# Edge schedules, weight splits in pieces and a new order in a pipelined attention and feed-forward kernel

### Which function is being tuned?

```python
def _L0_xattn_ref(x, c, Wq, bq, Wk, bk, Wv, bv, Wo, bo):
    ...
    q = jnp.einsum('oc,bct->bot', Wq, x) + bq[None, :, None]
    k = jnp.einsum('oc,bct->bot', Wk, c) + bk[None, :, None]
    v = jnp.einsum('oc,bct->bot', Wv, c) + bv[None, :, None]
    q = _rope(_split_heads(q))
    k = _rope(_split_heads(k))
    v = _split_heads(v)
    scale = 1.0 / math.sqrt(K_CH)
    scores = jnp.einsum('bhtc,bhsc->bhts', q, k) * scale
    p_attn = jax.nn.softmax(scores, axis=-1)
    out = jnp.einsum('bhts,bhsc->bhtc', p_attn, v)
    b, _, t, _ = out.shape
    out = out.transpose(0, 1, 3, 2).reshape(b, CHANNELS, t)
    return jnp.einsum('oc,bct->bot', Wo, out) + bo[None, :, None]

def _L0_ffn_ref(x, W_fc, W_proj):
    ...
    h = jnp.square(jax.nn.relu(jnp.einsum('bsd,fd->bsf', x, W_fc)))
    y = jnp.einsum('bsf,df->bsd', h, W_proj)

    def step(mem, _):
        reset = jax.lax.stop_gradient(spike_fn(mem - THRESHOLD))
        mem_new = BETA * mem + y - reset * THRESHOLD
        spk = spike_fn(mem_new - THRESHOLD)
        return (mem_new, spk)
    mem0 = jnp.zeros_like(y)
    _, spks = jax.lax.scan(step, mem0, None, length=NUM_STEPS)
    return jnp.sum(spks, axis=0) / NUM_STEPS
x = x + jnp.tanh(g_xattn[0]) * _L0_xattn_ref(_layernorm(x, axis=-1), ctx_1024, ...)
x = x + jnp.tanh(g_ffn[0]) * _L0_ffn_ref(_layernorm(x, axis=-1), L0_ffn_W_fc, L0_ffn_W_proj)
```

### What does the change do?

The table of slots is another one. The first four and the last four units get shifts of their own against it (FIRST and LAST), and `place` and `due` apply them. The centring of the first feed-forward weights, their means and the splits of both weights become steps of the table: the high parts are made by ScalarE and the low parts by GpSimd, in eight pieces each. The unsplit first weights lie in the storage of x2 and fo and no longer in that of probs. The rows of ones are written by four transfers from a small tile instead of four fills. The fixed waits at the ends of iterations -1, 0 and 1 become waits of the steps that need them, and the waits for the banks ga and gb are taken from the step that held the bank before, whichever that is in the program's order. FIRST and LAST are cut to four lines each here.

```diff
+def take(eng, held, sem, value):
+
+    if held:
+        wait(eng, *held)
+    held[:] = sem, value
+
 SLOTS = 64
 SCHEDULE = {
-    "q": [46], "k": [47], "v": [47], "max": [69, 72, 76, 79, 87, 91, 100, 107], "turn_max": [107],
-    "score": [65, 70, 74, 78, 84, 90, 91, 96], "v_product": [76, 88, 101, 103], "wo": [107],
-    "turn": [51], "fc": [59, 63, 69, 72], "proj": [83, 90, 107, 109, 111, 117, 117, 117],
-    "q_out": [13], "k_out": [15], "v_out": [17], "ctx_high": [72], "xn_high": [71],
-    "exp": [24, 29, 37, 37, 38, 43, 54, 58], "u_out": [45, 68], "xh": [17],
-    "relu": [20, 28, 57, 63], "square": [21, 28, 67, 74], "high": [23, 38, 67, 75], "y_out": [18],
-    "ctx_low": [54], "rs1": [31], "scaled": [14], "rope": [28], "gated": [43], "x2": [71],
-    "low": [29, 30, 63, 63], "stats1": [52], "norm1": [61], "xn_low": [70], "turned": [16, 17],
-    "take_max": [26, 30, 34, 36, 43, 56, 58, 65], "max_parts": [73], "recip": [18], "stats2": [9],
-    "inverse2": [59], "xl": [16], "count": [19, 26, 29, 33, 37, 46], "load_x": [27],
-    "load_ctx": [46], "load_residual": [23], "stack": [56], "stack_max": [61], "move_sums": [6],
-    "move_v": [12], "put_sums": [22], "spread_sums": [43], "store": [53], "high_qk": [37],
-    "low_qk": [30],
+    "q": [33], "k": [41], "v": [37], "max": [48, 51, 55, 58, 62, 73, 86, 92], "turn_max": [97],
+    "score": [47, 49, 52, 55, 59, 60, 67, 75], "v_product": [55, 63, 86, 86], "wo": [90],
+    "turn": [41], "fc": [45, 45, 52, 59], "proj": [70, 83, 84, 96, 99, 108, 108, 113], "q_out": [2],
+    "k_out": [9], "v_out": [4], "ctx_high": [56], "xn_high": [52],
+    "exp": [16, 19, 23, 30, 34, 38, 41, 47], "u_out": [45, 64], "xh": [11],
+    "relu": [14, 18, 42, 47], "square": [16, 25, 57, 63], "high": [22, 37, 59, 65], "y_out": [25],
+    "ctx_low": [63], "rs1": [46], "scaled": [16], "rope": [22], "gated": [61], "x2": [70],
+    "low": [34, 53, 73, 77], "stats1": [46], "norm1": [56], "xn_low": [63], "turned": [25, 28],
+    "take_max": [27, 34, 40, 45, 48, 52, 61, 71], "max_parts": [76], "recip": [36], "stats2": [80],
+    "inverse2": [83], "xl": [19], "count": [40, 42, 47, 48, 55, 57], "load_x": [13],
+    "load_ctx": [33], "load_residual": [102], "stack": [51], "stack_max": [53], "move_sums": [10],
+    "move_v": [10], "put_sums": [28], "spread_sums": [36], "store": [56], "high_qk": [31],
+    "low_qk": [39], "means": [148], "centre": [41, 44],
+    "weight_high": [61, 62, 64, 78, 88, 91, 91, 105],
+    "weight_low": [26, 32, 32, 50, 53, 53, 54, 60],
 }
-
-    slot = SCHEDULE[step][n]
-    u = at(ahead - slot // SLOTS)
-    return u if slot % SLOTS == s and u.exists() else None
+EDGE = 4
+FIRST = {
+    "q": (31, -25, -31, 3), "k": (0, -34, -10, -7), "v": (-21, 3, 6, -3), "max": (-31, -1, 0, 0),
+    "turn_max": (-22, 13, 11, 0), "score": (0, 0, 2, 0), "wo": (-5, 0, 1, 0), "turn": (0, 1, 2, 3),
+    "q_out": (23, -8, -7, 0), "k_out": (-3, -18, 1, -3), "v_out": (0, 11, 7, 3),
+    "ctx_high": (-5, -13, -13, -19), "xn_high": (31, -5, 0, 0), "exp": (2, 4, 2, 0),
...
+}
+LAST = {
+    "q": (0, -2, 0, 1), "v": (-3, 2, 3, -15), "turn_max": (1, 6, -1, 0), "score": (0, 0, 0, 1),
+    "v_product": (0, 0, 1, -2), "wo": (-10, 4, -6, -3), "turn": (0, -7, -10, -10),
+    "fc": (0, 0, -4, 0), "proj": (0, -10, -9, 5), "q_out": (0, -6, 2, 1), "k_out": (-1, 4, -2, 0),
+    "v_out": (2, 0, 0, 0), "ctx_high": (1, -6, -8, -7), "xn_high": (11, -3, 0, 2),
...
+}
+
+def place(k, ahead, step, n):
+
+    slot = (k - ahead) * SLOTS + SCHEDULE[step][n]
+    if k < EDGE and step in FIRST:
+        slot += FIRST[step][k]
+    if k >= UNITS - EDGE and step in LAST:
+        slot += LAST[step][k - UNITS + EDGE]
+    return slot
+
 def due(i, s, ahead, step, n=0):
+
+    k = i + ahead - SCHEDULE[step][n] // SLOTS
+    for k in (k, *range(EDGE), *range(UNITS - EDGE, UNITS)):
+        if 0 <= k < UNITS and place(k, ahead, step, n) == i * SLOTS + s:
+            return Unit(k)
+    return None
...
         fence = sb("fence", [1, 1])
+        ones = sb("ones", [32, T], F32R)
         xa, xr = two("xa", [128, NB, T]), two("xr", [128, NB, T])
-        x2, fo = two("x2", [128, NB, T]), two("fo", [128, NB, T])
+        rows = sb("rows", [128, 4, NB, T])
+        x2, fo = [rows[:, 0, :, :], rows[:, 1, :, :]], [rows[:, 2, :, :], rows[:, 3, :, :]]
+
+        wfc_sb = rows[:, :, :, :].rearrange("p a b t -> p (a b t)").rearrange("p (n f) -> p n f", n=2)
         xn, ca = sb("xn", [128, NB, T]), two("ca", [128, NB, T])
...
-        wfc_sb = probs[:, 0:4, :, :].rearrange("p a n t -> p (a n t)").rearrange("p (n f) -> p n f", n=2)
         usb = sb("usb", [128, GROUPS, T])
...
                         sp.dma_start(dst[:, :], src).then_inc(s_w, 16)
-                    sp.dma_start(wfc_sb, wfc.rearrange("(n p) f -> p n f", p=128)).then_inc(s_ffn, 16)
-                    sp.dma_start(wproj_sb, wproj.rearrange("(n p) f -> p n f", p=128)).then_inc(s_ffn, 16)
-                    sp.wait_ge(s_const, 7)
+                    sp.wait_ge(s_const, 1)
+                    for p in range(2):
+                        for b in range(NB):
+                            first = HALF * b + KROWS
+                            sp.dma_start(stack[p][first:first + MROWS, :, 1, :].bitcast(F32),
+                                         ones[0:MROWS, :].unsqueeze(1).to_broadcast([MROWS, H, T]).bitcast(F32)
+                                         ).then_inc(s_fill, 16)
+                    sp.dma_start(wfc_sb, wfc.rearrange("(n p) f -> p n f", p=128)).then_inc(s_wfc, 16)
+                    sp.dma_start(wproj_sb, wproj.rearrange("(n p) f -> p n f", p=128)).then_inc(s_wproj, 16)
...
             pool.wait_ge(s_half, 2)
+            nc.gpsimd.memset(ones[:, :].bitcast(F32), 1.0).then_inc(s_const, 1)
+            pool.wait_ge(s_const, 1)
+            for p in range(2):
+                nc.gpsimd.memset(vp[p][:, :, :, D:2 * D], 1.0).then_inc(s_const, 1)
+            nc.gpsimd.memset(mean_sb[:, :], 1.0 / T).then_inc(s_const, 1)
+            pool.wait_ge(s_const, 4)
...
                 if i == -LEAD:
-                    for p in range(2):
-                        nc.gpsimd.memset(vp[p][:, :, :, D:2 * D], 1.0).then_inc(s_const, 1)
-                    nc.gpsimd.memset(mean_sb[:, :], 1.0 / T).then_inc(s_const, 1)
-                    for p in range(2):
-                        pool.wait_ge(s_const, 3 + NB * p)
-                        for b in range(NB):
-                            nc.gpsimd.memset(stack[p][HALF * b + 32:HALF * b + 64, :, 1, :].bitcast(F32), 1.0
-                                             ).then_inc(s_const, 1)
-                    pool.wait_ge(s_const, 7)
                     pool.wait_ge(s_w, 16 * 5)
...
+            def weight_low(n):
+                wait(pool, weight_hi, n + 1)
+                if n < 4:
+                    cols = slice(n % 2 * 512, n % 2 * 512 + 512)
+                    dst, src, high = (w[:, n // 2, cols] for w in (wfc_lo, wfc_sb, wfc_hi))
+                else:
+                    dst, src, high = (w[:, 2 * n - 8:2 * n - 6, :] for w in (wproj_lo, wproj_sb, wproj_hi))
+                nc.gpsimd.tensor_tensor(dst, src, high.bitcast(F32), ALU.subtract).then_inc(weight_lo, 1)
+
             def low_half(u, f):
...
                         low_qk(pool, nc.gpsimd, u)
+                    for n in range(8):
+                        if (u := due(i, s, 0, "weight_low", n)) and u.k == 0:
+                            weight_low(n)
                     if u := due(i, s, 3, "ctx_low"):
...
                     nc.scalar.activation(gate_f[:, :], gates[:, 1:2], ACT.Tanh).then_inc(s_gate, 1)
-                if i == -1:
-                    act.wait_ge(s_split, 2)
+
+            def weight_high(n):
+
+                if n < 4:
+                    wait(act, s_centred, n // 2 + 1)
+                    cols = slice(n % 2 * 512, n % 2 * 512 + 512)
+                    dst, src = wfc_hi[:, n // 2, cols], wfc_sb[:, n // 2, cols]
+                else:
+                    wait(act, s_wproj, 16)
+                    dst, src = wproj_hi[:, 2 * n - 8:2 * n - 6, :], wproj_sb[:, 2 * n - 8:2 * n - 6, :]
+                nc.scalar.activation(dst, src, ACT.Copy).then_inc(weight_hi, 1)
             def rectify(u, f):
+                if u.k == 0 and f == 0:
+                    wait(act, weight_lo, 8)
                 wait(act, fc_mm, u.count(FCH, f + 1))
...
                 for s in range(SLOTS):
+                    for n in range(8):
+                        if (u := due(i, s, 0, "weight_high", n)) and u.k == 0:
+                            weight_high(n)
                     if u := due(i, s, 3, "ctx_high"):
...
                                             ).then_inc(s_gscaled, 1)
-                if i == -1:
-                    dve.wait_ge(s_mean, 1)
-                    for n in range(2):
-                        nc.vector.tensor_tensor(wfc_sb[:, n, :], wfc_sb[:, n, :],
```

(148 more changed lines are left out.)

112 lines of the change are left out of this document (56 added, 56 removed).

### What did one profiled run look like?

The page is one execution under the profiler, slowest core; times in us unless marked ns, Lnnn a source line. Parts: engine busy times, 40 slices in busy tenths (PEclk is TensorE's granted clock), DMA queues, the critical chain, the costliest instruction groups (busy, mean ns, idle before and its releaser), DMA issues.

```text
span 1033.4 us, 21197 instructions
## 1 busy us (share of the span) xinstructions
PE 910.6 (88%) x7882; PEld 688.9 (67%) x7882; DVE 755.9 (73%) x1167; ACT 684.6 (66%) x995; POOL 550.7 (53%) x362
## 2 busy tenths in 40 slices
PE   1556799899999899999988999999998999999996
PEld 0333467677776577777766777777776777777776
DVE  4677558777777677777887777778777777876645
ACT  1134477677776666777777677767776677776674
POOL 4333355656565365566554556656655666663233
PEclk8656689999999799999999999999999999999999
DMA  4825555566666446666655566666665666665120
GB/s 144 127 44 86 93 99 105 100 121 121 112 111 105 94 92 116 117 100 114 122 106 101 106 115 111 109 108 122 116 114 98 113 115 126 113 108 95 41 57 31
DMA packets 123478, 106.72 MB, mean 103 GB/s; under 512 B 22000, under 2 KB 123120, under 8 KB 123376
## 3 DMA queue, kind: packets, MB, share of 16 engines
q1 hardware_dynamic: 123376, 105.37, 56.2%
HBM read 36.11 MB, written 8.91 MB: 44 GB/s over the span
## 4 chain that ended last, share of the span: by engine, by line
PE 74%; DVE 11%; ACT 5%; DMA 3%; issue 3%; SPq 3%; POOL 1%; DVEq 0%; ACTq 0%; POOLq 0%
PE y_bank L858 17%; PE u_bank L820 13%; PE score_banks L803 10%; PE max_banks L787 8%; PE ga L844 7%; PE gb L844 7%; DVE mx L626 4%; ACT probs L498 4%; PE ga L745 3%; DVE cnt L592 3%; PE ga L721 3%; PE ga L754 3%; PE gb L721 2%; PE ga L764 2%; DMA sums<-usb 1%
## 5 line engine op out<-in xcount | busy, mean ns | idle before, releaser
L626 DVE TENSOR_REDUCE mx<-max_banks 128x4 f32<-128x1024 f32 x256 | 313.2, 1223 | 100.4 <-PE max_banks L787 100.0
L498 ACT ACTIVATE probs<-score_banks 128x1024 f32<-128x1024 f32 x256 | 262.4, 1025 | 118.1 <-PE score_banks L803 109.1
L373 POOL TENSOR_TENSOR hid_lo<-hidden,hid_hi 128x512 fp32r<-128x512 f32 x128 | 175.7, 1381 | 96.7 <-ACT hid_hi L432 96.5
L803 PE MATMUL score_banks<-stack 50*128 50x256 f32 x1024 | 133.5, 341 | 44.6 <-ACT probs L498 40.6
L858 PE MATMUL y_bank<-wproj_hi,hid_hi 128*128 128x256 f32 x512 | 162.3, 317 | 0.4 <-POOL hid_lo L373 0.4
L820 PE MATMUL u_bank<-probs,vp 128*32 128x256 f32 x2048 | 151.7, 429 | 0.1
L787 PE MATMUL max_banks<-stack 48*128 48x256 f32 x1024 | 125.7, 326 | 29.4 <-DVE mx L626 28.5
L803 PEld LDWEIGHTS score_banks<-stack 50*128 50x128 f32 x1024 | 80.7, 195 | 99.2 <-ACT probs L498 73.3
L858 PE MATMUL y_bank<-wproj_hi,hid_lo 128*128 128x256 f32 x512 | 143.8, 281 | 0.0
L858 PE MATMUL y_bank<-wproj_lo,hid_hi 128*128 128x256 f32 x512 | 143.5, 280 | 0.0
L639 DVE TENSOR_TENSOR turned<-qk,sin_sb 32x1024 f32<-32x1024 f32 x64 | 100.3, 1567 | 35.9 <-ACT qk L450 25.3
(11 more groups left out here) (92 smaller groups left out, 1766.8 us busy)
## 6 DMA issues: line engine op xcount, KB each, us to landing
stack<-parts SPq DMA_DIRECT2D x192, 256.0 KB, 6.6
xa<-in_x SPq DMA_DIRECT2D x32, 256.0 KB, 3.0
ca<-in_ctx SPq DMA_DIRECT2D x32, 256.0 KB, 2.9
xr<-in_x SPq DMA_DIRECT2D x32, 256.0 KB, 2.8
oc<-usb SPq DMA_DIRECT2D x128, 64.0 KB, 2.5
rec<-scratch SPq DMA_DIRECT2D x128, 64.0 KB, 2.3
out<-fo SPq DMA_DIRECT2D x32, 256.0 KB, 2.1
stack<-mparts SPq DMA_DIRECT2D x128, 8.0 KB
```

The lines of the kernel that those rows point to most:

```text
L373: nc.gpsimd.tensor_tensor(hid_lo[:, f, :, :], hid[f % 2], hid_hi[:, f, :, :].bitcast(F32), ALU.subtract).then_inc(lo_done, 1)
L498: nc.scalar.activation(probs[:, 2 * (h % 4):2 * (h % 4) + 2, :, :], score_banks[:, :, :].rearrange("p b (n t) -> p b n t", n=2), ACT.Exp, ...
L626: nc.vector.tensor_reduce(mx[u.par][:, :, :, h], max_banks[:, :, :].rearrange("p b (n t) -> p n b t", n=2), AX.X, ALU.max, negate=True).th ...
L803: last = nc.tensor.matmul(score_banks[:, b, half * T:(half + 1) * T], k[rows, half * 128:half * 128 + 128], q[rows, :], start=True, stop=True)
```

### How fast was the old version?

| | us |
|---|---|
| time, median of 3 runs | 1041.5 |
| lowest and highest | 1040.64, 1051.83 |
| the profiled execution's own time | 1035.17 |
| its span in the profile | 1033.4 |
| TensorE (PE) busy | 910.6 (88%) |
| VectorE (DVE) busy | 755.9 (73%) |
| ScalarE (ACT) busy | 684.6 (66%) |
| GpSimd (POOL) busy | 550.7 (53%) |
| mean granted clock of TensorE | 0.935 |

### What did the forecast say?

The prediction took TensorE to bound the middle, busy 190 of 200 us, with time open at the start. From 1041.5 us it took 8 (middle), 18 (start) and 4 (end): about 1012 us, between 987 and 1038.

### Did it help?

Run time went down by 3.2%.

The changed kernel takes 1011.24 us (median of 4 runs, 1009.22 to 1011.65), the kernel before 1046.66 us in its 4 runs (1040.64 to 1061.01). The ratio is 0.9676, with a 95% interval of 0.960 to 0.975: faster by 2.5 to 4%. The ratios leave out every run over 1.5% above its own kernel's fastest, which takes more runs from the kernel before, with its wide spread, than from the others, so the medians show more gain than the ratios do. The profiled execution of the kernel before was one of its quick ones (1035.17 us), that of the changed kernel is 1009.22 us; so the two traces show 26.0 of the 35 us between the medians.

What follows compares the result with a forecast made beforehand.

Steps and rivals of the forecast that it cites:

- The middle: Between the edges: a better order of scores, maximum products and feed-forward products wins 0.3 us in each of 28 units, 8 us.
- The strongest way to the other side: Middle: TensorE waits 1.2 us more in each of 28 units, 34 us, outweighing the edges: 1056 us; chance of slower 0.12.
- The start: 30 to 120 us: moved weight splitting, no fixed waits and first units filling gaps win a third of 56 us: 18 us.
- The end: Last 24 us, where TensorE works 15.4: shifts of the last units should win 4 us.
- The four transfers of ones: At the start: they cost SyncE about 2.6 us of issuing, mostly beside the path, and free GpSimd from four fills.

### Why the time fell, and where the prediction was right and wrong

The main cause of the gain is one step that the new order moves on VectorE. The reciprocal of the softmax row sums stood ahead of the first maximum of each period, waiting 0.8 to 2.7 us for a transfer of the sums (46.9 us over 24 units); now it stands behind the second maximum and waits for nothing there. Where the sums came latest, in eight of 27 units, VectorE's step behind the reciprocal, a compare of the spike count, also came up just behind the start of an instruction of GpSimd and ended only with it: the first maximum started 7.0 us into the unit in place of 5.7 to 5.9, the maxima fell behind and TensorE waited 1.8 us for them. With this one step moved in the kernel before, it took 1008.3 us against 1040.6; with this one step put back in the changed kernel, it took 1046.4 against 1011.2. Sending the sums earlier instead gave 1021.9 against 1040.9: 26.4 us of VectorE's wait were left, but no product of TensorE waited for a maximum.

Point by point:

- **The total.** Forecast 1012 us, measured 1011.24. That it came so close is luck. The forecast took 30 us off 1041.5, the measured medians are 35.4 us apart, and the terms were well off, in the traces 14.4 us for the middle where 8 were forecast, 10.9 for the start where 18 were, 0.7 for the end where 4 were; the largest part had a cause that was not named.
- **The middle, 8 us less: 0.3 us for each of 28 units, with TensorE's bound of 190 busy us in 200 and ScalarE's waits for scores as the ground for it.** This is the step that failed. 27 units, measured between the starts of one step of ScalarE (its copy `xh`, once per unit), took 780.3 us in place of 794.7, 14.4 less, but not by a slightly shorter unit: the undisturbed unit grew from 28.0 to 28.85 us, 23 us over 27, and the disturbances of 39 us went. The prediction took the average of 29 us for the pace of every unit, where a series of the starts of one step shows 28.0 with jumps. It looked at ScalarE's 72.8 us of waits for scores, which did fall to 39.7, and missed the smaller row below it, 46.9 us of VectorE for the sums. Why the new undisturbed unit is longer was not isolated.
- **The strongest way to the other side: TensorE waits 1.2 us more per unit for exponentials and maxima, 1056 us.** (With the same gains at the edges its terms add up to 1053.5.) The undisturbed unit is in fact 0.85 us longer, hidden behind what the reciprocal gave back, though not shown to be so by those waits. Of the wait for exponentials between the first scores, foreseen as half a microsecond twice per unit, 0.89 us once per unit is there; the kernel before has one of 1.12 us elsewhere in its unit.
- **The start, 18 us.** The direction holds, the size does not: the first `xh` starts at 115.5 in place of 126.4 us, 10.9 less. The granted clock between 30 and 120 us rose from about 0.60 to about 0.72 on average. The prediction credited the weights' move to ScalarE and GpSimd; with that and the waits by step alone, in the old order, the first `xh` started at 123.2 us, 3 us less, and the kernel took 1030.4 us against 1040.6 with an interval of the ratio of 0.988 to 1.000. The other 8 us come with the new order and the shifts of the first units, which were not tried apart from each other.
- **The end, 4 us.** From the end of these 27 units, at the 28th `xh`, to the end of the kernel the trace has 111.6 us in place of 112.3: 0.7.
- **The four transfers of ones.** Forecast were 2.6 us of issuing on SyncE; it was 2.9 us, ahead of the loads of the weights. Whether the start paid for them was not tried.

Old order, new weights and the moved reciprocal together took 1007.4 us, with 768.2 us for the 27 units against 780.3. Against the kernel before with only the reciprocal moved (126.1 us to the first `xh`, 768.6 us for the 27 units) the changed kernel gains 10.6 us at the start and 1.9 at the end and loses 11.7 us in the middle; so the rest of the change brings next to nothing together.

The kernel before also varied from run to run, 1021.7 to 1061.0 us in all its runs, and the changed one only 1009.2 to 1011.7. With the reciprocal moved alone the spread was 1004.3 to 1010.0. In the trace of the kernel before a compare that started 0.10 us behind an instruction of GpSimd was let in first and one that started 0.13 us behind was not, which was worth 2.4 us of the unit; so the late sums made the time uneven as well as long.

### What carries over to other kernels?

In an in-order engine, put a step that awaits a transfer behind the steps that release the busiest engine, not ahead of them, even where its wait looks short. Take the starts of one step in every unit before pricing an order: a series of 28.0 us with jumps to 36 is another problem than an average of 29.4. When a large edit gains, move its steps one at a time in both kernels; here one number of the table carried nearly all of it.

### What did the runs show of the hardware?

The granted clock of TensorE fell in the middle of the kernel, in a unit of 29.5 us in which the engine was busy for 28.3. Stretches of the kernel before around such a fall, whose last idle time before was the 1.12 us in which the eighth score product waits for the exponential:

```profile
257.50:261.50 4.00, 2.88 (x36) 1.92 (x28) 3.77 (x8) 2.99 (x5) 2.15 (x4) 1.00 0.19 66
261.50:265.00 3.50, 3.50 (x32) 1.92 (x36) 2.12 (x5) 3.05 (x5) 0.95 (x1) 0.52 0.44 99
265.00:269.00 4.00, 4.00 (x33) 2.69 (x26) 2.83 (x5) 2.79 (x5) 1.55 (x1) 0.99 1.15 144
```

TensorE had been idle for part of the first stretch (busy 2.88 of 4.00 us), ran at 0.52 in the second, which is its lower level of 1.2 GHz for nearly all of it, and was back at 2.4 GHz in the third. A unit with one such fall takes 1.5 to 1.6 us more, 29.5 or 29.6 against 28.0. Only some units have it although all have the wait: eight of 27 with the reciprocal moved, ten with the sums sent earlier. With a product with v put into this wait no unit of 29.5 us was left behind the first, where the kernel before has three, which speaks for the wait as the cause without showing it, as four longer units of that kernel still lost clock. The Trainium skill (TensorE: Matmul & The Clock Gate, section "What's actually happening") describes a gate that sets the clock by how busy the array has lately been and runs freely beside the kernel; that the same wait brings a fall in one unit and not in the next agrees with it. In the changed kernel, where the longest such wait is 0.9 us, the clock stayed at 1.00 from 180 us to 980 us.

VectorE and GpSimd held each other up. In the kernel before a compare of VectorE on 128x512 values took 0.36 to 0.40 us when it came up just ahead of the end of one GpSimd instruction, and 1.12 to 1.44 us when it started 0.13 us or more behind the start of the next one; that one took 1.29 us when it came first and 1.43 us at 221.00 us, where the compare did.
